# Graph attention in float32: score products as two 64-row tiles, and a head's attention product in one burst

**Profile.** One profiled execution on the slowest core, in us unless ns is written; L12 is line 12 of the kernel. 1 busy time (PEld: TensorE's weight loads), 2 busy tenths in 40 slices (PEclk: granted clock), 3 DMA queues, 4 the chain that ended last, 5 costly groups with the idle time before them and its releaser, 6 DMA issues.

```text
span 1289.2 us, 36935 instructions
## 1 busy us (share of the span) xinstructions
PE 1217.3 (94%) x12672; PEld 672.0 (52%) x12672; DVE 1074.5 (83%) x2346; ACT 1035.8 (80%) x1793; POOL 713.8 (55%) x651
## 2 busy tenths in 40 slices
PE   6799999999899998999989999899998999999987
PEld 4445555555455554555545555455554555555544
DVE  5798888988789887998879978799787997888885
ACT  3788788888788886888878888788887888887885
POOL 3667455664547644576455754557445674454543
PEclk9899999999999998999999999999999999999999
DMA  7441224313143131432315222243123322224101
GB/s 227 150 107 34 67 67 107 92 35 87 48 108 91 46 88 36 113 86 60 75 39 133 79 51 75 57 111 91 34 75 89 100 71 54 63 64 111 42 2 50
DMA packets 70338, 100.34 MB, mean 78 GB/s; under 512 B 10496, under 2 KB 36352, under 8 KB 70144
## 3 DMA queue, kind: packets, MB, share of 16 engines
q1 hardware_dynamic: 70144, 97.82, 29.0%
HBM read 22.28 MB, written 8.39 MB: 24 GB/s over the span
## 4 chain that ended last, share of the span: by engine, by line
PE 88%; DVE 6%; issue 4%; SPq 1%; DMA 1%; DVEq 0%; ACT 0%; ACTq 0%
PE block_t L397 24%; PE scores L385 21%; PE parts L413 20%; PE prep L337 10%; PE prep L344 5%; PE prep L361 5%; DVE ring L533 3%; PE prep L350 2%; DVE probs_t L547 2%; SPq L234 1%; PE prep L331 1%; DMA k<-ring 0%; PE block_t L361 0%; PE block_t L337 0%; DVE rowmin L533 0%
## 5 line engine op out<-in xcount | busy, mean ns | idle before, releaser
L690 POOL TENSOR_SCALAR ring<-ring,rowinv 128x1024 f32<-128x1024 f32 x512 | 574.6, 1124 | 541.0 <-DVE rowinv L539 528.5
L533 DVE CUSTOM_DVE_ANT_0 ring<-scores,mask 128x1024 f32<-128x1024 f32 x512 | 625.1, 1221 | 178.1 <-PE scores L385 168.3
L626 ACT ACTIVATE ring<-ring,rowmin 128x1024 f32<-128x1024 f32 x512 | 590.0, 1152 | 92.9 <-DVE rowmin L533 81.9
L385 PE MATMUL scores<-k,q 128*128 128x512 f32 x1024 | 417.4, 489 | 21.4 <-issue 18.0
L397 PEld LDWEIGHTS block_t<-ident,ring 64*128 64x128 f32 x8192 | 303.2, 140 | 232.2 <-issue 232.2
L635 ACT COPY probs_t<-block_t 128x512 f32<-128x512 f32 x512 | 300.0, 586 | 135.3 <-PE block_t L397 134.5
L397 PE MATMUL block_t<-ident,ring 64*128 64x64 f32 x8192 | 367.1, 229 | 36.0 <-DVE probs_t L547 29.3
L547 DVE COPY probs_t<-block_t 128x512 f32<-128x512 f32 x512 | 351.2, 686 | 3.9 <-PE block_t L397 3.8
L385 PEld LDWEIGHTS scores<-k,q 128*128 128x128 f32 x1024 | 169.4, 191 | 268.3 <-DVE rowmin L533 140.9
L413 PE MATMUL parts<-probs_t,v 128*32 128x512 f32 x2048 | 276.5, 613 | 0.8 <-DVE probs_t L547 0.8
L626 ACT ACTIVATION_READ_ACCUMULATOR ring<-ring,rowmin 128x1 f32 x512 | 96.2, 188 | 0.0
(11 more groups left out here) (55 smaller groups left out, 426.8 us busy)
## 6 DMA issues: line engine op xcount, KB each, us to landing
q<-split SPq DMA_DIRECT2D x248, 128.0 KB, 2.7
k<-split SPq DMA_DIRECT2D x240, 128.0 KB, 2.7
xh<-in_x_dram SPq DMA_DIRECT2D x32, 256.0 KB, 4.1
res<-in_x_dram SPq DMA_DIRECT2D x32, 256.0 KB, 3.0
out_dram<-res SPq DMA_DIRECT2D x32, 256.0 KB, 2.1
mask<-in_adj_dram SPq DMA_DIRECT2D x8, 512.0 KB, 6.8
k<-ring SPq DMA_DIRECT2D x16, 128.0 KB, 2.8
q<-ring SPq DMA_DIRECT2D x8, 128.0 KB, 2.8
```

What stands on the lines that cost most here:

```text
L385: mm = pe.matmul(scores[u % 2][:, n * QH:(n + 1) * QH], q4[half][:, j, qt * P:(qt + 1) * P], k4[g][:, j, n * QH:(n + 1) * QH], start=True, ...
L533: dve.tensor_tensor_reduce(ring[:, slot, :], scores[u % 2][:, :], mask[:, half * QT + qt, :], 1.0, 3.4e38, ALU.add, ALU.min, rowmin[:, slo ...
L626: act.activation(ring[:, slot, :], ring[:, slot, :], ACT.Exp, bias=rowmin[:, slot:slot + 1], scale=-1.0, accum_out=rowsum[:, slot:slot + 1 ...
L690: pool.tensor_scalar(ring[:, slot, :], ring[:, slot, :], rowinv[:, slot:slot + 1], 1.0, ALU.mult, ALU.mult).then_inc(probs_ready, 1)
```

**Old kernel.**

| what | before |
|---|---|
| median of three runs | 1291.12 us (1291.04 to 1291.58) |
| the profiled execution, its span | 1290.98 us, 1289.2 us |
| mean granted TensorE clock | 0.988 of full speed |
| busy: TensorE, VectorE, ScalarE, GpSimd | 94%, 83%, 80%, 55% |
| chain that ended last: TensorE, VectorE, issue | 88%, 6%, 4% |
| transposes, scores, attention product on that chain | 24%, 21%, 20% |

**Reference program.**

```python
h = jnp.maximum(_layernorm(x, axis=-1), 0.0)          # x: (8, 1024, 256), adj: (1024, 1024)
q = (h @ Wq + bq).reshape(b, n, 8, 32)                # k and v likewise
scores = jnp.einsum('bqhd,bkhd->bhqk', q, k) / jnp.sqrt(jnp.float32(32))
scores = scores + (1.0 - adj)[None, None, :, :] * -1000000000.0
attn = jax.nn.softmax(scores, axis=-1)
out = jnp.einsum('bhqk,bkhd->bqhd', attn, v).reshape(b, n, 256)
return x + out @ Wo + bo
```

**Modification.** In `k4`, keys 0 to 511 now lie in rows 0 to 63 and keys 512 to 1023 in rows 64 to 127, the high parts and the low parts in two planes. A unit's scores are formed by four products of 64 rows instead of two of 128 rows: each row tile has its own half of the keys and its own bank, and accumulates high and low. Both halves of a head's attention product are issued in the second unit of the head that follows, instead of in its first and third.

```diff
-        k4 = [sb(f"k4_{g}", [P, HG, N], F32R) for g in range(G)]
+        k4 = [sb(f"k4_{g}", [P, HG, 2, QH], F32R) for g in range(G)]
...
-                        dst = k4[arg[0]][r * 2 * HD:(r + 1) * 2 * HD, j, arg[1] * QH:(arg[1] + 1) * QH]
+                        dst = k4[arg[0]][arg[1] * QP:(arg[1] + 1) * QP, j, r, :]
                         src = rows[:, r, :].unsqueeze(1).broadcast_to([HD, 2, QH])
...
-                for n in range(N // QH):
-                    mm = pe.matmul(scores[u % 2][:, n * QH:(n + 1) * QH], q4[half][:, j, qt * P:(qt + 1) * P],
-                                   k4[g][:, j, n * QH:(n + 1) * QH], start=True, stop=True)
+                for part in range(2):
+                    for r in range(2):
+                        rows = slice(r * QP, (r + 1) * QP)
+                        mm = pe.matmul(scores[u % 2][:, r * QH:(r + 1) * QH], q4[half][rows, j, qt * P:(qt + 1) * P],
+                                       k4[g][rows, j, part, :], start=(part == 0), stop=(part == 1))
...
-                    if s % QT in (0, 2):
-                        if s >= QT:
-                            attend(b, s // QT - 1, s % QT // 2)
-                        elif not first:
-                            attend(b - 1, HEADS - 1, s % QT // 2)
+                    if s % QT == 1:
+                        for i in range(2):
+                            if s >= QT:
+                                attend(b, s // QT - 1, i)
+                            elif not first:
+                                attend(b - 1, HEADS - 1, i)
```

**Forecast.** VectorE's round trip, about 2.3 us, was taken to bound bare even units, TensorE's work full ones. Per batch 16 x 2.1 - 8 x 1.05 = 25, about 200 us; less tiles (26) and delays, about 165: 1291 + 165 = 1456; predicted 1455 (1385 to 1510).

**After the run.** Change in run time: +13.6%.

The changed kernel takes 1465.35 us (median of four runs, 1464.70 to 1471.53) against 1291.19 us before (median of four, 1291.04 to 1291.58): a ratio of 1.1359, with a 95% interval of 1.1328 to 1.1390. That is 174 us more. The profiled execution of the changed kernel took 1471.53 us, the slowest of its four runs, so its span of 1469.7 us lies some 6 us above the others.

The account below looks back on a forecast made before the run.

Parts of the forecast that it names:

- Bare even units: First and third units without a preparation share: 22 of 32 per batch, two more nearly so, stay at 2.3 us.
- The second unit grows: Second unit of four, nearly always with a preparation share: two added halves lengthen it by about 2.1 us, 16 per batch.
- Even units with a preparation share: The other eight first and third units per batch: each gets about 1.05 us shorter without its half.
- The 64-row tiles save about 26 us: Second and fourth units, 32 per batch: scores sharing the transposes' tile shape may save about 0.1 us each, 26 us in all.
- delays of VectorE that were to vanish: Long units: some VectorE delays vanish; no separate size given, included in going from about 200 to about 165 us more.
- VectorE gains a lead in the long unit: Bare even units run at TensorE's pace, about 1.3 us; 176 save 1.0 us each, about 1280 us; faster given 0.05.
- the two row tiles run one after the other: Score products in second and fourth units: tiles in sequence lose about 0.4 us per unit, 105 us more; no own chance.

Follow-up runs that it names:

- the burst alone: Kernel before with both attention halves issued in the second unit of four, scores still 128-row products: 1430.23 us, ratio 1.1073.

**Why the prediction was right.**

The main cause is placement. A unit is one head and 128 queries; TensorE starts each with transposes, and a head's four units take turns. Before, an attention half (1.06 us of TensorE) sat in each first and third unit of a head. A unit there without a preparation share lasted 2.30 us, filled by TensorE. Without the half it lasts almost as long, because the next transposes wait for a round trip through VectorE: scores, mask pass, copy of the transposed block. The change took the halves out of there, and TensorE waits instead: idle time ahead of the transposes for VectorE's copy rose from 29 to 210 us. It put them into the second unit, which was full, and whose median length rose from 2.20 to 4.12 us. With the burst alone the kernel took 1430.2 us, 138 of the 174 us. With the halves kept apart and merely moved into the second and fourth units it took 1420.5 us, so it is not the burst as such that costs. With the burst kept, but each unit's scores issued right behind the transposes and so ahead of the burst, the changed kernel fell from 1465 to 1376.8 us.

- **Forecast of 1455 us (1385 to 1510), slower with a chance of 0.93.** Measured 1465.35 us. Direction and size held.
- **"Bare even units (a head's first and third, without other work) stay at 2.3 us, waiting."** They did: median 2.30 us in the changed kernel, with TensorE idle for 1.12 us in two such units of its trace. This is the step that carries the forecast, and it was read from one unit of the trace before that happened to hold no extra work. That the size held is luck. That unit lies in the first batch; in the six looped batches the round trip takes 2.20 us with the old scores (bare units with the burst alone), and the 64-row scores, which were to save time, made it 2.30 us.
- **"The second unit grows by 2 x 1.05 = 2.1 us, 269 us over 128 heads."** Oversized. It grew by 1.92 us; in sum 223 us. The eight products in a row take 1.92 us, less than two halves of 1.06.
- **"Even units with a preparation share lose about 1.05 us each, 67 us."** Somewhat oversized: first and third units gave back 38 and 18 us, 56 together; the medians of those with a share fell by 0.83 and 0.39 us.
- **"The 64-row tiles save about 26 us."** Wrong in sign, and the step that failed. Alone they cost 24 us (1316.6 us, ratio 1.0196), and on top of the burst 35 us (1465.35 against 1430.23). The step took 0.1 us off each second and fourth unit, because scores and transposes now have the same tile shape. Two things were missed. These units end with a wait for VectorE anyway: in the kernel before, the transposes behind them started 0.10 us after VectorE's copy in 189 of the 210 with a share (from the second batch on). And the preparation products have 128 rows. Behind them 128-row scores had their first weights loaded 0.27 to 0.59 us before the product's end, 64-row scores 0.07 us before it; the next transposes then came 0.50 us after that end instead of 0.39, and VectorE's mask pass 0.86 us instead of 0.66. The saving is there only behind an attention half, which has another shape than either kind of scores (transposes after 0.50 us instead of 0.60, mask pass no earlier). The Trainium skill says in "TensorEngine Tiling (Array Packing)", section "Key Properties", that a change of tiling mode drains TensorE; the late load agrees with that. No run tried another shape for the preparation products, so the drain is argued and the lost overlap is what is shown.
- **Why the tiles cost more beside the burst:** in a bare unit behind a preparation share the mask pass started 0.36 us after the transposes with tiles and 0.26 us without, so the round trip and with it the unit became 2.30 instead of 2.20 us. So the sum came out near the measured one partly because errors cancelled: too much for the second units and for the round trip with the old scores, too little for the tiles. Some 9 us more were taken off for delays of VectorE that were to vanish (200 - 26 was put down as 165); no run shows that term, and VectorE's idle time for scores rose from 168 to 305 us.
- **Rival: VectorE gains a lead in the long unit, 1280 us.** It did not, for the reason given: the next scores stood behind the burst, and VectorE's idle time for scores rose from 168 to 305 us. With the scores issued ahead of the burst the lead exists, and bare third units took 1.62 us. The time then was 1376.8 us and not 1280: the second unit still held 4.07 us of TensorE's work, and the lead does not last four units, as the 1.94 us of bare first units show.
- **Rival: the two row tiles run one after the other.** They do not. The two tiles' products start 3 ns apart and the next pair 0.33 us later (medians of the changed kernel); two 128-row products start 0.34 us apart, and either block of scores takes 0.73 us. The Trainium skill says in "TensorEngine Tiling (Array Packing)", section "Key Properties", that different tiles load and multiply in parallel; the trace agrees, with the 3 ns.

What stays open: 12 of the 174 us are neither in the burst's 138 nor in the tiles' 24, and are put down to the 0.1 us of the bare units only by the unit lengths. TensorE's mean granted clock was 0.988 before and 0.984 in three runs of the changed kernel (0.979 in the profiled one), so a few microseconds may lie there; no run separates them. Why the round trip takes 0.1 us longer in the written-out batches is not known. Issuing the scores first was not tried without the burst, nor with 128-row scores.

**What to carry to other kernels.**

Where two engines hand a block back and forth once per unit, a unit has a floor, the length of the round trip; extra work is free up to that floor and costs its full length above it, so spread it over the units that would wait. Look in the trace for a unit that happens to hold no extra work: its length is the floor, and no average of busy time shows it. Read it in the part of the program that runs most often. Before changing a product's tile shape, look at the shape of the product ahead of it and not only at the one behind. If work must be bunched, issue what the other engine waits for ahead of the bunch.

**What the runs showed of the hardware.**

- How early the scores' first weight load began went by the tile shapes (medians from the second batch on). It was 0.27 to 0.59 us before the end of the product ahead where 128-row scores followed 128-row preparation products, and 0.22 us where 64-row scores followed the 64-row transposes; it was 0.07 us wherever the shapes differed, for either kind of scores. The Trainium skill states in "TensorE: Matmul & The Clock Gate", section "The mechanism", that a load is pulled ahead where the row group differs or the background weight buffer is the target; the 128-row case here, with all rows in use by both, agrees only with the second of these.
- VectorE's mask pass followed the scores faster in the looped batches than in those written out: where it waited for them, it started 0.26 us after the transposes in the six looped batches of the kernel before and 0.37 and 0.36 us in the first and last, and units set by the round trip lasted 2.20 and 2.30 us. The kernel with the burst alone shows the same; in the changed kernel the times are 0.36 us in the looped batches and 0.47 and 0.45 us in the others. Why is open.
- At a turn of the loop TensorE stood idle for about 4 us in both kernels, waiting for nothing that the profile shows, and was then granted 0.50 of its clock, the lower level of 1.2 GHz, for some microseconds (502.3 to 508 us before, 573.4 to 579.6 after); a block of scores took 1.22 us there instead of 0.73.
